# Weights products of two tensor passes, even and odd tiles on different halves of the PE array's rows

## The edit

The hidden values of a group are loaded in two transfers: even tiles to partitions 0 to 47, odd tiles to partitions 64 to 111, each from runs of 128 values. The second layer's weights (49 rows) are loaded twice, to partitions 0 and 64. The product of an even tile then reads partitions 0 to 48, that of an odd tile partitions 64 to 112. The count of products, their sizes, their PSUM banks and their order stay.

```diff
+HALF = EP // 2
...
-        hidden = sb("hidden", [D48 + 1, 2, G * EP])
+        hidden = sb("hidden", [EP, 2, G * EP])
...
-        wfc2 = [sb(f"wfc2_{n}", [D48 + 1, W2]) for n in range(2)]
+        wfc2 = [sb(f"wfc2_{n}", [EP, W2]) for n in range(2)]
...
-            load(wfc2[0][:, :], fc0w2)
-            load(wfc2[1][:, :], fc1w2)
+            for v in range(2):
+                load(wfc2[0][HALF * v:HALF * v + D48 + 1, :], fc0w2)
+                load(wfc2[1][HALF * v:HALF * v + D48 + 1, :], fc1w2)
...
-                            sp.dma_start(hidden[0:D48, s, :], hidden_of[n * D48:(n + 1) * D48,
-                                                                       wide_group(2 * i + s)]).then_inc(q.hidden_in[s], 16)
+                            for v in range(2):
+                                sp.dma_start(
+                                    hidden[HALF * v:HALF * v + D48, s, 0:G // 2 * EP].rearrange("p (u e) -> p u e", e=EP),
+                                    hidden_of[n * D48:(n + 1) * D48, wide_group(2 * i + s)].rearrange(
+                                        "p (u v e) -> p u v e", v=2, e=EP)[:, :, v, :]).then_inc(q.hidden_in[s], 16)
...
-                    pe.wait_ge(q.hidden_in[s], earlier_dma[name] + 16 * i + 16)
+                    pe.wait_ge(q.hidden_in[s], 2 * earlier_dma[name] + 32 * i + 32)
                     for u in (2 * half, 2 * half + 1):
                         pe.wait_ge(q.weights_taken, 4 * earlier[name] + 8 * i + 4 * s + u + 1)
                         for v in range(2):
-                            j = 2 * u + v
-                            last = M.matmul(bank(2 + 2 * (u % 2) + v)[:, 0:W2], hidden[:, s, j * EP:(j + 1) * EP],
-                                            wfc2[n][:, :], start=True, stop=True)
+                            rows = slice(HALF * v, HALF * v + D48 + 1)
+                            last = M.matmul(bank(2 + 2 * (u % 2) + v)[:, 0:W2], hidden[rows, s, u * EP:(u + 1) * EP],
+                                            wfc2[n][rows, :], start=True, stop=True)
                         last.then_inc(q.weights_ready, 1)
```

More of the change, by code:

```diff
@@ L301, in gnn_kernel @@
         earlier_dma = {name: 16 * SSTEPS * (0 if name == "gcn2" else turn) for name, turn in turn_of.items()}
-        N_LOADS = 1 + 2 + len(brow) + 1 + 2 + KB * 5
+        N_LOADS = 1 + 2 + len(brow) + 1 + 4 + KB * 5
         EDGE_LOADS = ((src_i, src), (dst_i, dst), (w_in, eweight), (type_i, etype))
```

## What the kernel has to compute

```python
def _edge_weights(edge_attr, w1, b1, w2, b2):
    h = jax.nn.relu(edge_attr @ w1 + b1)          # (E, 48)
    return h @ w2 + b2                            # (E, 320)
...
w = _edge_weights(edge_attr, fc0_w1, fc0_b1, fc0_w2, fc0_b2)
wa = w[:, :NS * NS].reshape(E, NS, NS)
wb = w[:, NS * NS:].reshape(E, NS, NV)
x = node_attr[dst]
msg_s = jnp.einsum('ei,eij->ej', x, wa) * inv
msg_v = jnp.einsum('ei,eij,ec->ejc', x, wb, sh1) * inv
out = _seg_mean(concat(msg_s, msg_v), src, N)
... # batch norms of s0 and v0, then the second pass:
w = _edge_weights(edge_attr, fc1_w1, fc1_b1, fc1_w2, fc1_b2)
path_a = jnp.einsum('ei,eij->ej', s0[dst], wa)
path_b = jnp.einsum('eic,ec,eij->ej', v0[dst], sh1, wb)
```

## Baseline

| | |
|---|---|
| time, median of 3 | 8251.21 us (8246.0 to 8260.82) |
| profiled execution | 8250.27 us, its span 8248.5 us |
| PE busy | 6446.3 us (78%) |
| DVE busy | 5145.9 us (62%) |
| ACT, POOL busy | 3329.1 us (40%), 2598.5 us (32%) |
| L985 on PE: 3776 records, mean 691 ns | 1969.2 us busy, first at 4657.0 us, last at 7378.7 us |
| L985 in the chain that ended last | 23% of the span |
| granted TensorE clock, mean | 0.583 of full speed |

### One profiled run, no edit

How to read it: one execution, slowest core, us unless ns; L and a number is a source line. 1 busy time by engine, 2 the same in 40 slices (tenths; PEclk the granted TensorE clock), 3 DMA queues, 4 the chain that set the end, 5 groups by cost and what they waited for, 6 DMA issues and landing times.

```text
span 8248.5 us, 159714 instructions
## 1 busy us (share of the span) xinstructions
PE 6446.3 (78%) x42178; PEld 4126.7 (50%) x42189; DVE 5145.9 (62%) x8797; ACT 3329.1 (40%) x8343; POOL 2598.5 (32%) x3632
## 2 busy tenths in 40 slices
PE   4444449997666667776777799999989999986776
PEld 1222224443444435554555566666656666655555
DVE  8666663335886765555555566666667777766555
ACT  0333333342111116665666433333333333335665
POOL 1777770001333331111111233333333333321111
PEclk8667665665555555555555555555556666656666
DMA  4111115564332211111111111111111111112221
GB/s 169 48 48 48 48 47 170 188 192 157 123 123 69 62 47 42 42 41 32 42 41 42 37 38 40 40 38 40 38 36 40 42 41 41 42 32 40 44 44 38
DMA packets 399512, 522.67 MB, mean 63 GB/s; under 512 B 169435, under 2 KB 169975, under 8 KB 399480
## 3 DMA queue, kind: packets, MB, share of 16 engines
q1 hardware_dynamic: 342264, 418.69, 18.2%
q10 hardware_dynamic: 32128, 77.83, 2.6%
q0 software_dynamic: 25088, 25.74, 0.9%
HBM read 356.50 MB, written 165.58 MB: 63 GB/s over the span
## 4 chain that ended last, share of the span: by engine, by line
PE 68%; issue 15%; POOL 9%; DVE 4%; DMA 2%; ACT 1%; DVEq 0%; SPq 0%; ACTq 0%; another core or an unknown queue 0%; POOLq 0%
PE ps L985 23%; PE ps L943 20%; PE ps L974 10%; POOL sorted_cells L494 9%; PE ps L871 4%; PE ps L937 3%; PE ps L969 2%; PE ps L863 2%; DVE prod L1516 1%; DMA cell<-sorted_cells 1%; PE ps L882 1%; PE ps L959 1%; PE ps L782 1%; PE ps L860 1%; DMA lo_rows<-lo_out 0%
## 5 line engine op out<-in xcount | busy, mean ns | idle before, releaser
L943 PE MATMUL ps<-parts,turned 128*128 x16992 | 1705.2, 269 | 386.6 <-issue 364.5
L609 ACT ACTIVATE od<-iota,lo_ring 128x128 bf16<-128x128 f32 x4720 | 1443.4, 388 | 1393.3 <-PE ps L964 412.5
L985 PE MATMUL ps<-wfc,hidden 49*128 49x320 f32 x3776 | 1969.2, 691 | 25.8 <-DVE prod L1516 25.7
L943 PEld LDWEIGHTS ps<-parts,turned 128*128 128x128 bf16 x16992 | 1395.7, 120 | 914.7 <-issue 708.3
L985 PEld LDWEIGHTS ps<-wfc,hidden 49*128 49x128 f32 x3776 | 1070.5, 297 | 565.5 <-issue 457.2
L531 POOL TENSOR_TENSOR rest<-message,pieces 128x128 f32<-128x128 f32 (+1 forms) x826 | 518.4, 628 | 2589.4 <-ACT pieces L684 2589.4
L1516 DVE TENSOR_TENSOR prod<-ps,chosen 128x640 f32<-128x640 f32 x944 | 776.6, 823 | 791.1 <-PE ps L985 786.5
L526 POOL TENSOR_TENSOR prod<-prod 128x640 f32<-128x640 f32 x472 | 689.3, 1460 | 1715.2 <-DVE prod L1516 1715.2
L974 PE MATMUL ps<-spr,od 128*128 128x240 bf16 x3776 | 822.1, 397 | 247.8 <-issue 193.4
L494 POOL DMA_INDIRECT sorted_cells<-cell,row_at x784 | 823.2, 1050 | 398.6 <-issue 246.8
L684 ACT CAST pieces<-message 128x128 bf16<-128x128 f32 (+1 forms) x826 | 249.6, 302 | 1430.3 <-DVE message L1442 608.2
(11 more groups left out here) (241 smaller groups left out, 6837.1 us busy)
## 6 DMA issues: line engine op xcount, KB each, us to landing
turned<-turned_src SPq DMA_DIRECT2D x472, 256.0 KB, 2.6
lo_wide<-lo_rows SPq DMA_DIRECT2D x236, 256.0 KB, 3.6
turned<-turned_dst SPq DMA_DIRECT2D x236, 256.0 KB, 2.9
hidden_all<-prod ACTq DMA_DIRECT2D x118, 384.0 KB, 4.1
hidden<-hidden_all SPq DMA_DIRECT2D x236, 192.0 KB, 3.0
sorted_cells<-blank ACTq DMA_DIRECT2D x2, 15104.0 KB, 68.5
cell<-sorted_cells SPq DMA_DIRECT2D x118, 256.0 KB, 4.1
turned_dst<-turned SPq DMA_DIRECT2D x118, 256.0 KB, 4.1
```

The costliest lines, as they stand in the source:

```text
L609: last = A.activation(to[:, j, :], iota[:, 0:EP], ACT.Abs, bias=lo(j), scale=-1.0)
L943: last = M.matmul(o, lhs, view[:, part, bass.ds(of[j] * width, width)], start=part == 0, stop=part == PARTS - 1)
L985: last = M.matmul(bank(2 + 2 * (u % 2) + v)[:, 0:W2], hidden[:, s, j * EP:(j + 1) * EP], wfc2[n][:, :], start=True, stop=True)
```

## Measured

The kernel now needs 5.2% less time.

| | before | after |
|---|---|---|
| time, median | 8253.53 us | 7827.34 us |
| ratio | | 0.9483 (95% interval 0.9466 to 0.9499) |
| ten1, first product of the weights to the end of its last half | 1369 us | 1058 us |
| ten2, the same | 1311 us | 1200 us |
| ahead of ten1, between the passes, behind ten2 | 4657 us, 42 us, 870 us | 4659 us, 35 us, 870 us |

The change saves 426 us, and the two tensor passes give nearly all of it, 311 + 111 = 422 us in the profiled executions. Ten1 fell from 11.6 to 9.0 us a group, ten2 from 11.1 to 10.2.

What follows compares the result with a forecast made beforehand. PE bounds the tensor passes; ten1 was to save 342 us and ten2, then bound by DVE, 236 us: together 578 us, so about 7,675 us, range 7,440 to 8,060.

Steps and rivals of the forecast that it cites:

- The main cause: Tensor passes: neighbouring products on different rows assumed to run side by side, shown by no row; 578 us saved together.
- The bound: Ten1 and ten2 before the change: PE bounds them, busy 794 of 800 us in ten1 at half clock.
- A half of a group's weights: PE in the tensor passes: five steps of 0.58 us in place of eight, so 2.9 us a half.
- The waits: After the change: 0.3 us a group in ten1; some 0.9 us for PE in ten2, with DVE at 8.3 us.
- the second transfer of the hidden values: Loads of each group: covered, since it lands in about 3.0 us and has most of a group's time.
- The clock: Both passes: if it rises once PE idles, they come near DVE's time and some 200 us more go.
- The slower end: No overlap, and 512-byte-run loads landing after 11.6 us: 236 groups wait some 0.3 us each, about 8,320 us; slower 0.08.

## Review

### Why the prediction was right, and where two of its terms were not

**The main cause.** Products of 49 rows on different halves of the array's rows run two at a time. The eight records of a half took 4.63 us at half clock before and 2.50 us after, each shown as long as it was (737 ns), but starting in pairs. With two loads, the second copy of the weights and both row ranges kept, but neighbours in order put on the same rows, a half took 4.63 us again and the kernel 8299.94 us, no less than the kernel before. So the pairing makes the gain; the copies and the place of the data give none.

**The bound was read rightly.** The prediction said that PE bounds the tensor passes and counted the whole gain there. They gave 422 us of the gain of 426; what lies ahead of them took 4659 us (4657 before) and what lies behind 870 us, as before.

**A half of a group's weights was sized too long.** The prediction counted five steps of 0.58 us for eight records, 2.9 us, because it let only the second record of one product meet the first of the next. Measured were 2.50 us: the eight records start as four pairs. This term alone would have given more than was forecast.

**The waits were sized too short, and this is the step that failed.** The prediction allowed 0.3 us of waits for a group of ten1 and 0.9 us for one of ten2, let DVE bound ten2, and called the second transfer of the hidden values covered. These loads did stay covered: PE's waits after the change name none for them. The load that is issued behind them, the gather's one-hot input, did not, and the prediction doesn't speak of it. It takes 2.8 us to land (2.9 before), but is issued only after the last product of an earlier group, and from there to the gather PE now needs 0.8 + 2.5 us in place of 0.8 + 4.6. The issue of the second hidden load puts it another 0.5 us back. Where a half ran at half clock, the gather started 4.7 us after that issue before; now PE is ready for it 1.8 us after. So the load is late in nearly every group: PE waited for it 232 times, 536.5 us in all, against 9.5 us before. A group of ten1 took 9.0 us (forecast 8.7), one of ten2 10.2 (forecast 9.2), and the kernel 7827 us in place of the 7675 forecast, inside the range of 7440 to 8060. Some of that is luck: the two misses go opposite ways, and without the wait the kernel took 7408.68 us, below the range.

**That wait is shown, not argued.** With this load issued ahead of the hidden ones and nothing else changed, the changed kernel took 7408.68 us, and DVE was busy for 94% and 97% of the two passes. The same edit in the kernel before gave 8196.39 us. So of a possible 788 us the order of the loads gave some 360 back. What part of it is the shorter half and what part the second hidden load's issue was not tried apart. With that second load but unpaired products PE waited for the gather's load only 16.0 us in all, so the load alone doesn't make the wait.

**The clock rose as the prediction allowed, but gave no 200 us.** It said that a clock that rises once PE idles would bring both passes near DVE's time, with some 200 us more gone. The granted clock was 0.50 in ten1 while PE was busy for 99% of it, 0.60 when it paused for the gather's input, and 0.78 when DVE set the pace; a half at the full 2.4 GHz took 1.35 us in place of 2.50 at 1.2 GHz. The passes came near DVE's time only when the wait for the load was gone.

**The slower end didn't come.** The prediction's way to a slower kernel was loads in short runs that land too late. Loads in runs of 512 bytes land after 2.3 us each (96 KB), where the one load of 192 KB took 3.0 us before.

### What to carry to other kernels

When an engine's work is to become shorter, list every transfer whose issue hangs on that work and whose use follows it: its lead shrinks with the work, even if the transfer itself isn't touched. Look at the order on the issuing queue: a load that is free to go but stands behind another load's wait has the other's lead, and moving it ahead was worth about as much as the change itself here (419 us in the changed kernel, 66 in the kernel before). For products with few rows to contract, 49 here, give neighbours in program order different halves of the array's rows, and then look for the next engine, here DVE at 94% and 97%.

### What was not expected of the hardware

- Float32 products of 49 rows on different row halves overlap wholly: their records start in pairs, so that eight take about half the time (starts within 1.7 us in place of 3.9, a half 2.50 us in place of 4.63), weight loads included.
- The order of two loads moved ten2 of the kernel before by 54 us, where the trace names only 9.5 us of waits for the later load. PE's busy time fell by 45 us and the granted clock rose from 0.62 to 0.65 with it; what links these to the order is left open.
